# A GNN megakernel on one core: one product of the first spreading stage moved from GpSimd to VectorE, and the all-nodes stage's instructions in another order

## The chip, the cores and the metric

One core of a Trainium2 chip runs the whole program. The metric is the device time of one execution in microseconds (us). The kernel before takes 2720.85 us, the median of 3 runs (2716.64 to 2722.42).

## The reference

Node features x (50000 x 64) pass through four graph layers over 25000 edges that are sorted by destination. Each layer is `x = x + layer(relu(layernorm(x)))`. Cut to what matters here:

```python
h = relu(layernorm(x)); x = x + L0(h)     # per-relation sums of gathered rows, times weight[r]
h = relu(layernorm(x)); x = x + L1(h)     # mean over incoming edges, @W, elu, then batch norm over all nodes:
#   out = (h - mu) * rsqrt(var + eps) * gamma + beta    =  a * h + c   (a, c: one number per channel)
h = relu(layernorm(x)); x = x + L2(h)     # attention over incoming edges
h = relu(layernorm(x)); x = x + L3(h)     # mean, min, max, std over incoming edges, then a gated unit (GRU):
#   r = sigmoid(ir + hr); z = sigmoid(iz + hz); n = tanh(i_n + r * h_n); out = (1 - z) * n + z * h
```

A node with no incoming edge gets only `c` from L1 and only a constant part from L3, so the kernel computes all 50000 nodes once as if they had no edge (the all-nodes stage, straight from x to out) and then overwrites the rows of nodes that are a destination.

## The kernel before, in words

The edges are cut into NPAIR = 25 pairs of 1024. XD and HH hold for every pair a 128 x 512 float32 block in on-chip memory: the destination rows, and the layer's kept values. The instruction streams of the engines are written out by hand, with semaphores; each engine runs its stream in order. There is no planner: the order of the calls in each engine's `body` is the schedule.

**First spreading stage** (`spread("s2", make_z=True)`, lines 1432 to 1618). It runs over the pairs from the last to the first, 25 rounds. Round i does this:
- GpSimd, `offset(i)`: the product ZT = HH * AB (line 1439, a of the batch norm; ZT is the one buffer XG[0]), then the sum XD = XD + ZT (line 1442), the semaphore "z".
- SyncE, `copy(i)`: waits for z, writes the XD block to HBM (line 1472) and copies it to the buffer Y[k] (line 1473); after it the flags of the pair are loaded (`lasts`, `flags`, line 871, two DMAs each).
- TensorE turns Y (line 1560), ScalarE adds c (line 1512), TensorE subtracts the mean (1567), ScalarE squares (1516), TensorE averages the squares (1573), ScalarE takes logarithm and exponential (1522, 1524): the norm's scale.
- GpSimd, `mask(i)`: the scale times the flags of last edges (line 1452).
- VectorE: relu and product (line 1602), then two scans against the edge order (line 1612), each followed by a copy of the carry (line 1614). ScalarE, `keep(i)`, copies the result into HH (line 1529).

The engines run ahead of one another by the order inside `body(i)`: GpSimd issues mask(i+1) and then offset(i+5); SyncE copy(i+5), lasts(i+4), flags(i+4); TensorE turn(i+4), centre(i+3), variance(i+2); ScalarE keep(i-1), offset(i+4), square(i+3), rstd(i+2). The first five offset calls stand ahead of mask(0). The same function without `make_z` runs again later ("s3").

**All-nodes stage** (lines 1930 to 2196). 50 units of 1000 nodes, 125 partitions by 8 rows. Unit i passes through: load (SyncE), `biased` (GpSimd, line 2004: x + c), `centre` (VectorE, 2134 and 2136), `square` (ScalarE, 2042), `variance` (VectorE, 2141), `roots` (ScalarE for two units at once, with a function table load ahead of it at line 72 and one behind it at line 2077, and 2047, 2050 between them), `normal` (VectorE, 2145), `turn` (TensorE, 2091), `ht` (ScalarE, 2031), `gates` (TensorE, lines 2099 to 2102: r, hn, z, in), `gate_r` (ScalarE, 2035), `reset` (VectorE, 2151), `finish` (TensorE, 2106), the tanh (ScalarE, 2069), h - n (VectorE, 2183), z(h - n) (VectorE, 2186), `combine` (GpSimd, 2011), `back` (TensorE, 2113), `output` (VectorE, 2158), `store` (SyncE). `gate_z` is line 2039. `back(i)` waits until `output(i-1)` has read its one PSUM bank. GpSimd also issues two indirect DMAs per unit in the first 40 units (line 2015), rows for the stage that follows.

## Time and profile before

| | |
|---|---|
| median of 3 runs | 2720.85 us |
| the profiled execution | 2720.15 us, its span 2718.5 us |
| busy | TensorE 69%, VectorE 73%, ScalarE 36%, GpSimd 58% of the span |
| first spreading stage | from 1014 to about 1191 us |
| all-nodes stage | from 1761 to about 2135 us |
| mean granted TensorE clock, whole run | 0.849 of full speed |

Times are microseconds from the start of the span. PE is TensorE's matmul, DVE VectorE, ACT ScalarE, POOL GpSimd, SPq SyncE's DMA queue. L1439 is line 1439 of the kernel. A row of the timeline gives the start, the duration, engine, line and operation, output and inputs by name, the shape, and in brackets how long the engine had been idle and what it waited for. A duration holds also the time in which an instruction that was issued could not proceed.

### The profile page before, as it was taken

To read this page: it belongs to the slowest core of one execution; us is meant where nothing else is said; L and a number is where in the kernel's file an instruction comes from. 1 tells how busy PE (TensorE), PEld (TensorE's weight loads), DVE (VectorE), ACT (ScalarE), POOL (GpSimd) and SP (SyncE) were. 2 spreads that over 40 slices of the span, in tenths; PEclk is the share of its full clock that TensorE was granted. 3 is DMA by queue.
4 is the path that set the end of the run, shared out by engine and by line. 5 is a ranking of instruction groups with operands and counts; after the bars stand their busy time and mean duration, and the time that the engine had idled before them with its cause. 6 is when DMAs were issued, how large, how long until landed. Compare 5 with 4: busy or idle time off the path is not lost. (4 is left out here: it accounts for less than half of the span.)

```text
span 2718.5 us, 27152 instructions
## 1 busy us (share of the span) xinstructions
PE 1887.3 (69%) x5928; PEld 939.8 (35%) x5928; DVE 1975.1 (73%) x3542; ACT 987.0 (36%) x1677; POOL 1583.0 (58%) x1463
## 2 busy tenths in 40 slices
PE   2459999996666654426555126467878699999895
PEld 1324444443444432212221112134434244443342
DVE  6948778775888864655554675879998588887773
ACT  0000000000111123434544005556666467776563
POOL 3656666774655536657774222356665247777775
PEclk9969999998777767767777557789999799999997
DMA  2124444443211213311111333222222445554441
GB/s 71 28 77 114 131 133 114 133 133 73 50 48 48 48 25 117 116 60 24 25 26 22 105 127 117 91 66 85 84 79 73 109 126 146 148 144 146 124 135 43
DMA packets 154298, 242.29 MB, mean 89 GB/s; under 512 B 45017, under 2 KB 72900, under 8 KB 153381
## 3 DMA queue, kind: packets, MB, share of 16 engines
q1 hardware_dynamic: 111870, 203.58, 24.1%
q0 software_dynamic: 38400, 37.35, 7.5%
q10 hardware_dynamic: 3958, 0.63, 0.1%
q8 instruction: 20, 0.33, 0.1%
q14 instruction: 50, 0.41, 0.0%
HBM read 183.38 MB, written 66.71 MB: 92 GB/s over the span
## 5 line engine op out<-in xcount | busy, mean ns | idle before, releaser
L1148 POOL DMA_INDIRECT G<-ta,ST x400 | 395.4, 989 | 220.0 <-issue 113.1
L1033 PE MATMUL ps<-big,W0S 128*128 128x512 f32 x800 | 353.9, 596 | 7.5 <-DVE big L1073 7.5
L2245 POOL DMA_INDIRECT out_dram<-XG,SCT x200 | 245.6, 1228 | 104.1 <-issue 104.1
L890 ACT ACTIVATE SQ<-XC 128x512 f32<-128x512 f32 x100 | 63.0, 630 | 538.5 <-DVE XC L885 538.5
L970 POOL DMA_INDIRECT G<-in_x_dram,ST x200 | 197.7, 989 | 88.1 <-issue 64.4
L1033 PEld LDWEIGHTS ps<-big,W0S 128*128 128x128 f32 x800 | 149.2, 191 | 177.7 <-issue 169.8
L919 DVE TENSOR_TENSOR_SCAN S<-FL,CR,ps 64x512 f32<-64x512 bf16 x100 | 127.7, 1277 | 91.8 <-PE ps L1056 89.9
L2238 POOL DMA_INDIRECT XD<-tb,ST x120 | 140.7, 1172 | 90.6 <-ACT ST L1142 54.6
L1153 PE MATMUL ps<-ident,H 128*128 128x128 f32 x300 | 60.9, 337 | 189.8 <-DVE H L906 186.8
L72 ACT ACT_TABLE_LOAD x57 | 73.1, 1283 | 318.8 <-PEq L68 314.8
L978 POOL DMA_INDIRECT XG<-in_x_dram,ST x136 | 137.7, 1012 | 77.9 <-issue 46.0
L1452 POOL TENSOR_TENSOR H<-G,big 128x512 f32<-128x512 f32 x50 | 70.1, 1402 | 151.7 <-ACT G L1524 143.9
L1612 DVE TENSOR_TENSOR_SCAN big<-big,CR,H 64x512 f32<-64x512 bf16 x100 | 152.5, 1525 | 7.2 <-DVE H L1602 1.5
L1073 DVE SCALAR_TENSOR_TENSOR big<-TY,cols,ps 128x512 f32<-128x512 bf16 x200 | 135.8, 742 | 0.0
L1236 PE MATMUL ps<-WHERE,big 128*128 128x196 bf16 x800 | 106.6, 306 | 40.0 <-DVE big L1275 34.7
L1560 PE MATMUL ps<-ident,Y 128*128 128x128 f32 x200 | 41.5, 344 | 133.2 <-DMA Y<-XD 133.1
L2011 POOL TENSOR_TENSOR XD<-XD 128x500 f32<-128x500 f32 x50 | 62.2, 1244 | 122.9 <-DVE XD L2186 122.9
L1153 PEld LDWEIGHTS ps<-ident,H 128*128 128x128 f32 x300 | 39.8, 168 | 240.9 <-DVE H L906 238.3
L1236 PEld LDWEIGHTS ps<-WHERE,big 128*128 128x128 bf16 x800 | 90.2, 121 | 52.0 <-issue 34.5
L1602 DVE SCALAR_TENSOR_TENSOR H<-ps,H 128x512 f32<-128x512 f32 x50 | 34.6, 692 | 97.3 <-POOL H L1452 93.7
L1670 POOL TENSOR_TENSOR big<-HH,big 128x512 f32<-128x512 f32 x25 | 33.6, 1343 | 119.7 <-DVE CR L921 56.6
L1282 DVE SCALAR_TENSOR_TENSOR big<-big,ps 128x196 bf16<-128x196 f32 x200 | 72.0, 416 | 38.8 <-PE ps L1236 33.8
(454 smaller groups left out, 4972.0 us busy)
## 6 DMA issues: line engine op xcount, KB each, us to landing
ta<-XD SPq DMA_DIRECT2D x50, 256.0 KB
Y<-XD SPq DMA_DIRECT2D x50, 256.0 KB, 2.4
W0S<-ew_d SPq DMA_DIRECT2D x25, 512.0 KB
TY<-rcnt_d SPq DMA_DIRECT2D x25, 512.0 KB
ta<-in_x_dram SPq DMA_DIRECT2D x25, 500.0 KB, 5.5
tb<-in_x_dram SPq DMA_DIRECT2D x25, 500.0 KB, 6.2
G<-in_x_dram SPq DMA_DIRECT2D x50, 224.0 KB
out_dram<-XG SPq DMA_DIRECT2D x50, 224.0 KB
```

The costliest lines, as they stand in the source:

```text
L72: nc.scalar.preload_act_table_set("natural_log_exp_and_others")
L919: nc.vector.tensor_tensor_scan(out[q, :], flags[q, :], data[q, :], carry[q, 0:1], ALU.mult, ALU.add).then_inc(sem(name), 1)
L970: nc.gpsimd.indirect_dma_start(G[k][:, c, :], None, x, bass.IndirectOffsetOnAxis(ap=ST[k][:, 0, c:c + 1], axis=0)).then_inc(sem(f"l0 src l ...
L978: nc.gpsimd.indirect_dma_start(XG[k][:, c, :], None, x, bass.IndirectOffsetOnAxis(ap=ST[k][:, 1, c:c + 1], axis=0)).then_inc(sem(f"l0 dst ...
L1033: ins = nc.tensor.matmul(PS[2 + 2 * h + m][:], W0S[:, g, 2 * m:2 * m + 2, :].rearrange("p l o -> p (l o)"), MASKED[h][g], start=(g == 0), ...
L1073: nc.vector.scalar_tensor_tensor(out=MASKED[h][g], in0=TY[k][:, 0, h * 512:(h + 1) * 512], scalar=col(C_G0 + g), in1=PS[h][:], op0=ALU.is_ ...
L1148: nc.gpsimd.indirect_dma_start(G[k][:, c, :], None, table, bass.IndirectOffsetOnAxis(ap=ST[k][:, 0, c:c + 1], axis=0)).then_inc(sem(f"{nam ...
L1153: ins = nc.tensor.transpose(out[:, j * P:(j + 1) * P], hrow(k, j), ident[:])
L1236: ins = nc.tensor.matmul(PS[LOOK[c % 4]][:, 0:HIN], HOT[k][:, a, at:at + P], WHERE[:, n, a * HIN:(a + 1) * HIN], start=(a + n == 0), stop= ...
L1612: nc.vector.tensor_tensor_scan(out[q, ::-1], RUNS[j][q, ::-1], HM[k][q, ::-1], CR[q, 0:1], ALU.mult, ALU.add).then_inc(sem(name + " spread ...
L2238: nc.gpsimd.indirect_dma_start(G3[k][:, c, :], None, tb, bass.IndirectOffsetOnAxis(ap=ST[k][:, 0, c:c + 1], axis=0)).then_inc(sem(f"l3 lan ...
L2245: nc.gpsimd.indirect_dma_start(out, bass.IndirectOffsetOnAxis(ap=SCT[:, k, c:c + 1], axis=0), ROW[k][:, c, :], None, bounds_check=N - 1, o ...
```

## The change

The product HH * AB goes to VectorE (`scaled`), into two buffers ZT[0] and ZT[1], and GpSimd waits for it before its sum; scaled(i) itself waits until the sum of round i-2 is done. Five `scaled` calls stand ahead of VectorE's loop; in `body(i)` scaled(i+5) comes last, behind the scans. GpSimd's order (mask(i+1), then the sum i+5) stays. GpSimd no longer waits for its own sum.

In the all-nodes stage the order of four engines changes, with no instruction added or removed: GpSimd does combine(i) ahead of biased(i+6); ScalarE in unit i does tanh(i), gate_r(i+1), gate_z(i+1), ht(i+2), in odd units the tables and roots(i+3), and square(i+5); TensorE issues gates(i+1) ahead of turn(i+2), with the waits for z and n just ahead of the matmuls that need them; VectorE does normal(i+2), h - n, z(h - n), reset(i+1), output(i-2), variance(i+4), centre(i+5).

```diff
--- before.py
+++ after.py
@@ -1433,14 +1433,12 @@
             with nc.Block() as block:
                 @block.gpsimd
                 def _(pool):
-                    def offset(i):
+                    def offset(i, k):
                         down = i * -1 + (NPAIR - 1)
                         xd = rows(XD[:, bass.ds(down * 512, 512)])
-                        nc.gpsimd.tensor_tensor(ZT[:], rows(HH[:, bass.ds(down * 512, 512)]), bcd(AB[:]), ALU.mult).then_inc(sem(name + " ah"), 1)
                         pool.wait_ge(sem(name + " ah"), i + 1)
                         pool.sem_inc(sem(name + " pool turn"), 1)
-                        nc.gpsimd.tensor_tensor(xd, xd, ZT[:], ALU.add).then_inc(sem(name + " z"), 1)
-                        pool.wait_ge(sem(name + " z"), i + 1)
+                        nc.gpsimd.tensor_tensor(xd, xd, ZT[k][:], ALU.add).then_inc(sem(name + " z"), 1)
 
                     def mask(i, m, j):
                         k = j % 2
@@ -1452,14 +1450,14 @@
                         nc.gpsimd.tensor_tensor(RSM[k], LV[k], LS[j], ALU.mult).then_inc(sem(name + " masked"), 1)
                     if make_z:
                         for i in range(5):
-                            offset(i)
+                            offset(i, i % 2)
                     mask(0, 0, 0)
 
                     def body(i, n, m, j):
                         if exists(i + 1):
                             mask(i + 1, m + (j + 1) // 4, (j + 1) % 4)
                         if make_z and exists(i + 5):
-                            offset(i + 5)
+                            offset(i + 5, (j + 1) % 2)
                     quads(pool, body, first=4, peel=4)
 
                 @block.sync
@@ -1593,8 +1591,16 @@
 
                 @block.vector
                 def _(dve):
+                    def scaled(i, k):
+                        down = i * -1 + (NPAIR - 1)
+                        if not (isinstance(i, int) and i < 2):
+                            dve.wait_ge(sem(name + " z"), i - 1)
+                        nc.vector.tensor_tensor(ZT[k][:], rows(HH[:, bass.ds(down * 512, 512)]), bcd(AB[:]), ALU.mult).then_inc(sem(name + " ah"), 1)
                     nc.vector.memset(CR[:], 0.0).then_inc(sem(name + " carry clear"), 1)
                     dve.wait_ge(sem(name + " carry clear"), 1)
+                    if make_z:
+                        for i in range(5):
+                            scaled(i, i % 2)
 
                     def body(i, n, m, j):
                         k = j % 2
@@ -1613,8 +1619,10 @@
                             dve.wait_ge(sem(name + " spread"), 4 * i + 2 * u + 1)
                             nc.vector.tensor_copy(CR[o, 0:1], out[q, 0:1]).then_inc(sem(name + " spread"), 1)
                             dve.wait_ge(sem(name + " spread"), 4 * i + 2 * u + 2)
+                        if make_z and exists(i + 5):
+                            scaled(i + 5, (j + 1) % 2)
                     quads(dve, body, first=4, peel=4)
-        ZT = XG[0]
+        ZT = XG
         spread("s2", make_z=True)
 
         stage_over()
@@ -2016,9 +2024,9 @@
                 for i in range(6):
                     biased(i, i // 2, i)
                 for i in range(UNITS):
+                    combine(i, i % 2)
                     if unit_exists(i + 6):
                         biased(i + 6, i // 2 + 3, (i + 6) % CYCLE)
-                    combine(i, i % 2)
                     for q in range(2 * i, 2 * i + 2):
                         if q < 8 * len(AHEAD):
                             ahead(q)
@@ -2053,13 +2061,12 @@
                     square(i, i % 2, i)
                 roots(0, 0)
                 roots(2, 2)
-                square(4, 0, 0)
                 ht(0, 0)
                 ht(1, 1)
                 nc.scalar.preload_act_table_set("sigmoid_and_others")
                 gate_r(0, 0)
                 gate_z(0, 0)
-                square(5, 1, 1)
+                square(4, 0, 0)
 
                 def body(i, n, j):
                     k = j % 2
@@ -2067,18 +2074,17 @@
                     if not (isinstance(i, int) and i < 2):
                         act.wait_ge(sem("d f"), i - 1)
                     nc.scalar.activation(ND[k], PS[7][:, 0:DW], ACT.Tanh, bias=col(C_DIN)).then_inc(sem("d n"), 1)
+                    if unit_exists(i + 1):
+                        gate_r(i + 1, 1 - k)
+                        gate_z(i + 1, 1 - k)
                     if unit_exists(i + 2):
                         ht(i + 2, (j + 2) % 4)
-                    if unit_exists(i + 1):
-                        gate_r(i + 1, 1 - k)
-                    if k == 0 and unit_exists(i + 4):
+                    if k == 1 and unit_exists(i + 3):
                         load_log_exp(act)
-                        roots(i + 4, j % 4)
+                        roots(i + 3, (j + 3) % 4)
                         nc.scalar.preload_act_table_set("sigmoid_and_others")
-                    if unit_exists(i + 1):
-                        gate_z(i + 1, 1 - k)
-                    if unit_exists(i + 6):
-                        square(i + 6, k, (j + 6) % 4)
+                    if unit_exists(i + 5):
+                        square(i + 5, 1 - k, (j + 5) % 4)
                 units(act, body)
 
             @block.tensor
@@ -2093,12 +2099,13 @@
 
                 def gates(i, j):
                     pe.wait_ge(sem("d ht"), i + 1)
+                    nc.tensor.matmul(PS[5][:, 0:DW], bd["dr"][:], HTD[j], start=True, stop=True).then_inc(sem("d gate r"), 1)
+                    nc.tensor.matmul(PS[6][:, 0:DW], bd["hn"][:], HTD[j], start=True, stop=True).then_inc(sem("d hn"), 1)
                     if not (isinstance(i, int) and i == 0):
                         pe.wait_ge(sem("d z"), i)
+                    nc.tensor.matmul(PS[4][:, 0:DW], bd["dz"][:], HTD[j], start=True, stop=True).then_inc(sem("d gate z"), 1)
+                    if not (isinstance(i, int) and i == 0):
                         pe.wait_ge(sem("d n"), i)
-                    nc.tensor.matmul(PS[5][:, 0:DW], bd["dr"][:], HTD[j], start=True, stop=True).then_inc(sem("d gate r"), 1)
-                    nc.tensor.matmul(PS[6][:, 0:DW], bd["hn"][:], HTD[j], start=True, stop=True).then_inc(sem("d hn"), 1)
-                    nc.tensor.matmul(PS[4][:, 0:DW], bd["dz"][:], HTD[j], start=True, stop=True).then_inc(sem("d gate z"), 1)
                     nc.tensor.matmul(PS[7][:, 0:DW], bd["din"][:], HTD[j], start=True, stop=False)
 
                 def finish(i):
@@ -2118,10 +2125,10 @@
 
                 def body(i, n, j):
                     finish(i)
+                    if unit_exists(i + 1):
+                        gates(i + 1, (j + 1) % 4)
                     if unit_exists(i + 2):
                         turn(i + 2, j % 2)
-                    if unit_exists(i + 1):
-                        gates(i + 1, (j + 1) % 4)
                     if began(i - 1):
                         back(i - 1, 1 - j % 2)
                 units(pe, body)
@@ -2164,19 +2171,12 @@
                 normal(0, 0, 0)
                 normal(1, 1, 1)
                 centre(4, 0, 4)
-                variance(4, 0, 0)
                 reset(0, 0)
-                normal(2, 0, 2)
-                centre(5, 1, 5)
 
                 def body(i, n, j):
                     k = j % 2
-                    if began(i - 2):
-                        output(i - 2, n - 1, k, (j + 6) % CYCLE)
-                    if unit_exists(i + 5):
-                        variance(i + 5, 1 - k, (j + 5) % 4)
-                    if unit_exists(i + 3):
-                        normal(i + 3, 1 - k, (j + 3) % 4)
+                    if unit_exists(i + 2):
+                        normal(i + 2, k, (j + 2) % 4)
                     dve.wait_ge(sem("d n"), i + 1)
                     if not (isinstance(i, int) and i < 2):
                         dve.wait_ge(sem("d f"), i - 1)
@@ -2186,8 +2186,12 @@
                     nc.vector.tensor_tensor(FD0[k], FD0[k], ZD[k], ALU.mult).then_inc(sem("d z(h - n)"), 1)
                     if unit_exists(i + 1):
                         reset(i + 1, 1 - k)
-                    if unit_exists(i + 6):
-                        centre(i + 6, (j + 6) % 4, (j + 6) % CYCLE)
+                    if began(i - 2):
+                        output(i - 2, n - 1, k, (j + 6) % CYCLE)
+                    if unit_exists(i + 4):
+                        variance(i + 4, k, j % 4)
+                    if unit_exists(i + 5):
+                        centre(i + 5, (j + 5) % 4, (j + 5) % CYCLE)
                 units(dve, body)
                 output(UNITS - 2, UNITS // 2 - 1, 0, (UNITS - 2) % CYCLE)
                 output(UNITS - 1, UNITS // 2 - 1, 1, (UNITS - 1) % CYCLE)
```

## Rows read from the trace of the kernel before

**Rows 1.** Busy time by stretch: loop of the first spreading stage, all-nodes stage (us, PEclk, DMA share, GB/s)

```profile
1075.00:1168.00 93.00, 45.74 (x111) 20.97 (x112) 58.86 (x67) 40.88 (x68) 60.95 (x41) 0.74 0.33 118
1790.00:2120.00 330.00, 266.20 (x859) 135.03 (x857) 297.43 (x372) 217.60 (x376) 201.87 (x171) 0.99 0.27 76
```

**Rows 2.** Timeline of two rounds of the first spreading stage (all engines, rows chosen)

```profile
1125.96 1.15 POOL L1452 TENSOR_TENSOR H<-G,big 128x512 f32<-128x512 f32 x1 [3.74 <-ACT G L1524]
...
1127.08 1.26 POOL L1439 TENSOR_TENSOR XG<-HH,AB 128x512 f32<-128x512 f32 x1
1127.15 0.69 DVE L1602 SCALAR_TENSOR_TENSOR H<-ps,H 128x512 f32<-128x512 f32 x1 [3.67 <-POOL H L1452]
1127.93 1.49 DVE L1612 TENSOR_TENSOR_SCAN big<-big,CR,H 64x512 f32<-64x512 bf16 x1
...
1128.59 1.90 POOL L1442 TENSOR_TENSOR XD<-XD,XG 128x512 f32 x1 [0.25 <-POOL XG L1439]
...
1129.64 1.92 DVE L1612 TENSOR_TENSOR_SCAN big<-big,CR,H 64x512 f32<-64x512 bf16 x1
...
1131.28 0.54 SPq L1473 DMA_DIRECT2D Y<-XD  x1
...
1133.70 1.12 PE L1560 MATMUL ps<-ident,Y 128*128 128x128 f32 x4 [5.85 <-DMA Y<-XD]
...
1139.06 0.66 PE L1560 MATMUL ps<-ident,Y 128*128 128x128 f32 x4 [1.11 <-DMA Y<-XD]
...
1139.62 1.16 POOL L1452 TENSOR_TENSOR H<-G,big 128x512 f32<-128x512 f32 x1 [3.74 <-ACT G L1524]
...
1142.20 0.63 ACT L1524 ACTIVATE G<-G 128x512 f32<-128x512 f32 x1
```

**Rows 3.** Groups of instructions by line and shape: busy us, mean ns | idle before

```profile
L880 DVE TENSOR_TENSOR Y<-XD,CB 128x512 f32<-128x512 f32 x25 | 17.1, 683 | 0.0
...
L2042 ACT ACTIVATE SQ<-XC 128x512 f32<-128x512 f32 x26 | 16.3, 625 | 32.6 <-DVE XC L2136 32.6
```

**Rows 4.** Timeline, a scan near the end of the later spreading stage

```profile
1757.56 1.28 DVE L1612 TENSOR_TENSOR_SCAN big<-big,CR,H 64x512 f32<-64x512 bf16 x1
```

**Rows 5.** Timeline, SyncE's second copy at the start of the first spreading stage

```profile
1020.46 0.51 SPq L1473 DMA_DIRECT2D Y<-XD  x1
```

**Rows 6.** Timeline of the all-nodes stage: gates(3), gates(45), one waiting normal

```profile
1805.51 1.08 PE L2099 MATMUL ps<-big,BEFORE 128*128 128x500 f32 x2 [0.43 <-ACT XD L2069]
...
1938.13 2.29 DVE L2145 SCALAR_TENSOR_TENSOR H<-XC,big 128x512 f32<-128x512 f32 x1
...
2097.01 1.08 PE L2099 MATMUL ps<-big,BEFORE 128*128 128x500 f32 x2 [0.43 <-ACT XD L2069]
```

**Rows 7.** Timeline of the all-nodes stage near its end (rows chosen)

```profile
2085.99 0.68 DVE L2186 TENSOR_TENSOR XD<-XD,big 128x500 f32<-128x500 f32 x1
...
2086.59 0.73 DVE L2151 SCALAR_TENSOR_TENSOR S<-ps,cols,big 128x500 f32<-128x500 f32 x1
...
2098.82 1.28 ACT L72 ACT_TABLE_LOAD   x1
...
2102.16 0.68 ACT L2039 ACTIVATE big<-ps,cols 128x500 f32<-128x500 f32 x1
...
2107.41 1.00 PE L2106 MATMUL ps<-S,ident 128*128 128x500 f32 x2
...
2108.25 0.59 PE L2091 MATMUL ps<-ident,H 125*128 125x125 f32 x4
...
2108.45 0.68 ACT L2069 ACTIVATE XD<-ps,cols 128x500 f32<-128x500 f32 x1 [1.44 <-PE ps L2106]
...
2109.28 1.08 PE L2099 MATMUL ps<-big,BEFORE 128*128 128x500 f32 x2 [0.43 <-ACT XD L2069]
...
2109.95 0.68 DVE L2186 TENSOR_TENSOR XD<-XD,big 128x500 f32<-128x500 f32 x1
...
2113.14 1.00 PE L2106 MATMUL ps<-S,ident 128*128 128x500 f32 x2
```

## What the change was predicted to do

> **What bounds the kernel now.** I first read the busy time by stretch, to know how full the engines are in the two stages that are touched. In the first spreading stage no engine is full: in 93 us GpSimd is busy for 61 and VectorE for 59, and the granted TensorE clock is 0.74 of full speed. In the all-nodes stage VectorE is busy for 297 of 330 us [rows 1]. So the first is bound by a chain, the second by an engine or by what makes its instructions long.
>
> Then the timeline of two rounds of the spreading stage [rows 2]. Follow one loop of waits: mask at 1125.96, 1.12 us later the product, 1.51 later the sum, which ends at 1130.49, then 0.79 until the copy to Y is issued, 2.42 until TensorE can turn it, 5.92 until the next mask at 1139.62: in all 13.66 us. The rows between are ScalarE's and TensorE's in their written order. ScalarE issues offset(i+4) ahead of rstd(i+2), so mask(i) releases the block i+4, and that one stands ahead of the scale of mask(i+2). The loop therefore passes two rounds: **6.83 us a round**. The other of the two rounds is turned at 1139.06 and its exponential is issued at 1142.20 and takes 0.63, so from turn to a possible mask it needs about 4.0 instead of 5.9: the clock. The four transposes take 1.12 us at the low level (1.2 GHz) after 5.85 us of idle and 0.66 at the high one (2.4 GHz) after 1.11.
>
> The second thing in these rows: scans and GpSimd instructions lengthen each other. A scan alone takes 1.28 [rows 4]. Here the scan issued at 1127.93 takes 1.49 and ends 1.08 after the product ended; the sum issued at 1128.59 ends 1.07 after that scan; the next scan ends 1.07 after the sum [rows 2]. Each waits for the whole of the other. The Trainium skill ("SBUF — State Buffer", "SBUF: two separate sides") calls this an exclusive lock on a port pair that a VectorE instruction with two SBUF inputs and a GpSimd instruction share. The trace agrees with it: 1.07 to 1.08 us from one end to the next, three times.
>
> In the all-nodes stage the same shows as a `normal` of 2.29 instead of 0.68 us; 42 units pass from gates(3) to gates(45) in 291.5 us [rows 6]: 6.94 a unit, **13.88 a pair**.
>
> **Part one: the product goes to VectorE.** Off GpSimd: 25 instructions of 1.26, and with the gap 1.51 of the loop. On VectorE: 25 of 0.68, the row of the same shape with a broadcast operand [rows 3]. The trace has no such product behind scans; its bounds are 0.68 and 2.29, the length of a VectorE instruction of this kind that was held by GpSimd [rows 6]. I take 0.68 plus 0.1, since GpSimd has at most the mask left to hold it with. The first-loop sum becomes 13.66 - 1.51 = 12.15, and the sum itself shrinks from 1.90 to about 1.4, because it now starts with the instruction at line 1602, which holds nothing up, and no longer in a scan: **11.65 for two rounds, 5.8 a round**, if TensorE stays at the low level in one of the two.
>
> Is there another limit? The new wait: behind sum i+5 on GpSimd stands mask(i+2), and the sum waits for VectorE's whole round i. Per round VectorE: 0.78 from line 1602 to the first scan; that scan held by the sum (issued 0.2 after the product, ends at 1.46, the scan 1.08 later: 2.54); carry to 2.72; the second scan held by the mask to 3.48 and ending at 4.56; carry 4.73; product to 5.5. So **VectorE's round is 5.5**, near the 5.8. In its own loop of three rounds (mask, scans, product, sum, copy, turn, scale, next mask but two) the sum is 1.2 + 5.3 + 1.4 + 0.8 + 2.4 + 4.0 or 5.9 = 15.1 or 17.0: 5.0 or 5.7 a round. With the three together I take **5.7**. SyncE's queue: three issues a round and their pieces, under 4 us, fit. Twenty rounds carry a product in the loop: 20 x (6.83 - 5.7) = 22.6 us. At the start copy(1) was issued at 1020.46 [rows 5] after two products and two sums in a row; it now comes about 1.5 earlier, and the eight flag issues and copy(2) behind it with it; the first sum in the loop comes 0.8 earlier again. Part one: **-25 us**.
>
> GpSimd's dropped wait for its own sum costs and gives nothing: the next instruction is in order behind it, and waits for its own inputs.
>
> **Part two: the all-nodes order.** Combine ahead of biased puts GpSimd's two long instructions under VectorE's reset, output, variance and the reduction of centre, which read PSUM or one input; then the up to 1.6 us (2.29 - 0.68) for which `normal` or h - n is held in a unit today vanish. By VectorE's eight instructions of about 0.65 a unit would be 5.3. TensorE needs as much: 0.84 for finish, 0.59 for turn, 3.86 for four gates and back [rows 7], 5.3.
>
> But two things do not get that fast. First, in odd units ScalarE holds the table block, 3.34 us from load to gate_z in today's order [rows 7], now between ht and the next tanh. Second, output(i-2) now stands behind reset(i+1), and TensorE's back(i-1), which stands ahead of finish(i+1), waits for it. The loop from finish of an odd unit to finish two units on: finish 0.84, four gates 3.36, turn to ht 0.79, ht 0.58, table block 3.34, square 0.55 (it takes 0.63 [rows 3], the next starts a little earlier), tanh to z(h - n) 1.50, to reset 0.60, to output 0.65, output 0.73 (as reset, which also reads PSUM), to back 0.05, back 0.46 [rows 7]: **13.45 a pair** against 13.88. 21 pairs: 9.0 us. The start gains about 1.5 (gates(1) no longer stand behind turn(2) and tanh(0)), the end loses as much (a table block in unit 45). Of the other moves: gates r and hn without the wait for z and n cost nothing, as HTD and the PSUM banks are free by then; DMAs of SyncE are issued by the same semaphores, later by less than a unit, with eight blocks of x loaded ahead; the indirect DMAs keep their place behind both. Part two: **-9 us**.
>
> Sum against the profiled execution (2720.15, as good as the median, 2720.85): 2720 - 25 - 9 = **2686 us**.
>
> **Rivals.**
> A. *The order is faster than my chain*: if back is not held by output, finish follows reset by 0.78 and the pair is 13.45 - 1.89 + 0.78 = 12.34: 21 x 1.54 = 32 us instead of 9, 2663 us. For: the wait is felt only where output is late. Against: the semaphore is in the code, and output behind reset.
> B. *The all-nodes stage stands still*: the square waits for centre, now last on VectorE, and tanh stands behind the square; with the chain above a unit a little longer, 13.9 a pair. Only part one is left, 2695 us. For: in even units the square does come 1.0 us after the tanh is ready.
> C. *The clock stays low in both rounds, or the copy lands later because transfers are denser*: 6.1 to 6.3 a round, part one 13 us, 2698. For: TensorE idles 5.85 us before it falls now, and would idle near 3 in each round.
> D. *Slower.* In every round of the spreading stage the two engines hold one another in turn: product held by the mask, sum by the product, scan by the sum. If the product costs its upper bound, 2.29, and the scans stay at today's 1.49 and 1.92, VectorE's round is 0.78 + 1.49 + 1.92 + 2.29 + 0.5 for carries and gaps = 7.0, and 0.8 more because the sum now comes ahead of the first scan and not inside it: 7.8. It decides from 6.83 on: 20 x 1.0 = +20, with my all-nodes stage 2731. Against: the holding times, 2 x 1.08 + 1.16 + 1.26 + 0.68, add up to 5.3. The Trainium skill ("GPSIMD Engine Reference", "Key points") has GpSimd contend with every VectorE instruction of two SBUF inputs, which the product is: by that rule the move relieves GpSimd, but not what both share.
> E. *It does not do what it says*: excluded but for a part; both edits are plain.
>
> **How the numbers follow.** Mine 0.55, A 0.12, B 0.15, C 0.12, D 0.06. A measurement of this kernel can tell about 0.2%, 5.4 us. Faster by more than that: all but D and tails, 0.91; same 0.04; slower 0.05. The range takes in C below its worst (2706) and most of A (2664).
>
> **What would show it.** Masks 5.5 to 5.9 us apart in the spreading stage instead of 6.8, evenly spaced; scans mostly 1.28, the sum 1.3 to 1.5; VectorE's product 0.7. In the all-nodes stage `normal` and h - n at 0.68 throughout, VectorE idle ahead of h - n in every other unit by about 1.5 us, TensorE's back waiting for output. I am wrong on part one if masks stay over 6.3 apart, and on part two if a pair takes 12.4 or 14.

## The result, and the profile after

The changed kernel takes **2692.93 us** (median of 5 runs, 2692.04 to 2694.47), the kernel before 2716.64 us on the same chip (5 runs, 2715.94 to 2722.42): a ratio of 0.9905, interval 0.9893 to 0.9916 (the quotient of the two medians is 0.9913). The profiled execution's span is 2692.8 us. Forecast: 2686.0, range 2664 to 2706, faster with 0.91. The forecast started from 2720; with these five runs the kernel before is at 2716.64, so the fall of 34 us that was forecast stands against 24 by the medians and 26 by the ratio and by the two profiled spans.

First, where the 25.7 us between the two spans are. I took the start of the same instruction in both traces: first a mask that a product precedes, the mask twenty rounds on, the first gather of the next stage, the first `biased`, the first DMA behind the all-nodes stage.

| landmark | before | after | gained so far |
|---|---|---|---|
| mask(1) | 1043.02 | 1041.25 | 1.8 |
| mask(21) | 1180.49 | 1161.00 | 19.5 |
| first gather of the next stage (line 1148) | 1202.63 | 1185.15 | 17.5 |
| first `biased` | 1764.59 | 1745.07 | 19.5 |
| first DMA behind the all-nodes stage | 2136.89 | 2109.17 | 27.7 |
| end | 2718.5 | 2692.8 | 25.7 |

The spreading stage gained 17.5 us (forecast 25), the all-nodes stage 8.2 (forecast 9); 2.0 came and went in stages that the change does not touch. The tail of the spreading stage, from mask(21) on, takes 2.0 more than before.

The two stretches by engine, as in [rows 1], in the changed kernel (us from:to, length, busy time and instructions of PE, PEld, DVE, ACT, POOL, the granted clock, the DMA share, GB/s):

```profile
1075.00:1155.00 80.00, 51.08 (x107) 21.09 (x105) 68.56 (x81) 42.08 (x68) 33.95 (x27) 0.70 0.39 132
1765.00:2085.00 320.00, 260.18 (x838) 129.98 (x838) 240.40 (x369) 217.76 (x375) 198.99 (x171) 0.98 0.27 77
```

VectorE is now busy for 86% of the first stretch (68.56 of 80), GpSimd for 42%. In the second VectorE is down from 90% to 75% though it issues the same instructions. And the granted clock of the first has not risen: 0.70.

The groups of the first spreading stage (busy time, mean ns of one, idle time before them):

```profile
L1618 DVE TENSOR_TENSOR_SCAN big<-big,CR,H 64x512 f32<-64x512 bf16 x50 | 76.5, 1529 | 3.6 <-DVE H L1608 0.8
L1450 POOL TENSOR_TENSOR H<-G,big 128x512 f32<-128x512 f32 x25 | 35.5, 1422 | 74.9 <-ACT G L1522 71.4 <-DVE XG L1598 3.5
L1441 POOL TENSOR_TENSOR XD<-XD,XG 128x512 f32 (+1 forms) x25 | 32.1, 1288 | 48.3 <-DVE XG L1598 48.3
L1598 DVE TENSOR_TENSOR XG<-HH,AB 128x512 f32<-128x512 f32 x25 | 24.8, 998 | 5.8 <-DVE CR L1620 3.3 <-POOL XD L1441 2.3
```

The sum is no longer held (1288 ns, before 1784), as forecast. The product costs 998 ns in the mean, not 780. The mask is still held: 1422 ns in the mean, where it takes 1.15 us alone (the row at 1120.38 below). That is what it was before:

```profile
L1452 POOL TENSOR_TENSOR H<-G,big 128x512 f32<-128x512 f32 x25 | 35.2, 1407 | 57.8 <-ACT G L1524 54.5 <-POOL XD L1442 3.3
```

The scans take 1529 ns in the mean, before 1648; 25 of the 50 are at their 1.28 (before 8), where the prediction expected most. Now two rounds of the timeline, as in [rows 2]:

```profile
1107.96 0.69 DVE L1598 TENSOR_TENSOR XG<-HH,AB 128x512 f32<-128x512 f32 x1 [0.18 <-DVE CR L1620]
1108.03 1.63 POOL L1450 TENSOR_TENSOR H<-G,big 128x512 f32<-128x512 f32 x1 [3.01 <-ACT G L1522]
1109.63 1.26 POOL L1441 TENSOR_TENSOR XD<-XD,XG 128x512 f32 x1
1111.65 0.54 SPq L1471 DMA_DIRECT2D Y<-XD  x1
1112.20 1.28 DVE L1618 TENSOR_TENSOR_SCAN big<-big,CR,H 64x512 f32<-64x512 bf16 x1
1112.26 2.17 POOL L1450 TENSOR_TENSOR H<-G,big 128x512 f32<-128x512 f32 x1 [1.36 <-ACT G L1522]
1113.92 1.05 DVE L1598 TENSOR_TENSOR XG<-HH,AB 128x512 f32<-128x512 f32 x1 [0.27 <-DVE CR L1620]
1114.13 1.11 PE L1558 MATMUL ps<-ident,Y 128*128 128x128 f32 x4 [3.56 <-DMA Y<-XD]
1115.04 1.92 PE L1565 MATMUL ps<-XC,W0S 128*128 128x512 f32 x2
1115.28 1.27 POOL L1441 TENSOR_TENSOR XD<-XD,XG 128x512 f32 x1 [0.86 <-DVE XG L1598]
1115.66 1.97 DVE L1618 TENSOR_TENSOR_SCAN big<-big,CR,H 64x512 f32<-64x512 bf16 x1
1117.34 0.54 SPq L1471 DMA_DIRECT2D Y<-XD  x1
1119.76 1.12 PE L1558 MATMUL ps<-ident,Y 128*128 128x128 f32 x4 [1.10 <-DMA Y<-XD]
1120.38 1.15 POOL L1450 TENSOR_TENSOR H<-G,big 128x512 f32<-128x512 f32 x1 [3.83 <-ACT G L1522]
```

Follow the prediction's loop. From the mask at 1108.03 it is 2.86 to the end of the sum (1110.89), 0.76 to the copy, 2.48 to the turn, and **6.25** from there to the mask at 1120.38: 12.35 for two rounds, where 11.65 was forecast. From the mask at 1112.26 it is 4.29 to the end of the sum, 0.79, 2.42, and 5.76 to the next mask but one (1125.52): 13.26; the two loops behind these take 11.07 and 10.49. In the loop from 1112.26 the sum waits 0.86 for the product, which stands behind both scans and is itself held for 0.4 by the mask; the mask was held by the scan. And the clock changes from loop to loop: the four transposes take 1.11 in the one and 1.12 in the other, but 0.66 in the loops behind them (turns at 1125.92 and 1131.95). So four loops are too few; here is the mean over twenty of them, from mask(1) to mask(20), each with the next mask but one as its end:

| two rounds, us | forecast | before | changed |
|---|---|---|---|
| mask to the end of the sum | 2.5 | 4.89 | 3.44 |
| from there to the turn | 3.2 | 3.14 | 3.13 |
| turn to the next mask but one | 5.9 | 5.57 | 5.51 |
| sum | 11.65 | 13.59 | 12.09 |

One term is longer than forecast, and it is the first. The last is a little shorter: it takes 4.1 us in three of the twenty loops and 4.9 to 6.3 in the others. 19 of the 20 masks that end a loop wait for ScalarE's exponential, so this chain still sets the pace. Over twenty rounds (mask(1) to mask(21)) the round is 5.99 us against 6.87. The masks are not evenly spaced, as the prediction had it, but 4.1 to 9.0 us apart.

The all-nodes stage, one pair of units, beside [rows 6, 7]:

```profile
1906.41 0.68 DVE L2183 TENSOR_TENSOR XD<-big,XD 128x500 f32<-128x500 f32 x1 [1.96 <-ACT XD L2076]
1908.44 0.68 DVE L2165 TENSOR_TENSOR XG<-ps,XD 125x512 f32<-125x512 f32 x1
1909.27 0.67 PE L2120 MATMUL ps<-ident,XD 128*125 128x128 f32 x4 [1.30 <-DVE XG L2165]
1909.78 1.00 PE L2113 MATMUL ps<-S,ident 128*128 128x500 f32 x2
1911.03 0.68 DVE L2152 SCALAR_TENSOR_TENSOR H<-big 128x512 f32<-128x512 f32 x1
1912.37 0.68 DVE L2183 TENSOR_TENSOR XD<-big,XD 128x500 f32<-128x500 f32 x1 [0.66 <-ACT XD L2076]
1913.97 0.59 PE L2097 MATMUL ps<-ident,H 125*128 125x125 f32 x4
1914.60 0.59 ACT L2039 ACTIVATE big<-ps 128x500 f32<-128x500 f32 x1 [0.59 <-PE ps L2097]
1915.21 1.28 ACT L72 ACT_TABLE_LOAD   x1
1915.23 0.67 PE L2120 MATMUL ps<-ident,XD 128*125 128x128 f32 x4 [0.67 <-DVE XG L2165]
1918.55 0.63 ACT L2050 ACTIVATE SQ<-big 128x512 f32<-128x512 f32 x1
1919.08 0.66 ACT L2076 ACTIVATE XD<-ps,cols 128x500 f32<-128x500 f32 x1
1919.77 0.68 DVE L2183 TENSOR_TENSOR XD<-big,XD 128x500 f32<-128x500 f32 x1 [1.96 <-ACT XD L2076]
```

`normal` (L2152) and h - n (L2183) take 0.68, VectorE waits 1.96 for the tanh in every other unit, and TensorE's back (L2120) waits for output (L2165) in both, as the prediction said. Its chain can be followed: finish (L2113) at 1909.78, turn (L2097) at 1913.97 behind the gates, ht at 1914.60, the table block from 1915.21 to the square at 1918.55, the tanh at 1919.08. From h - n to h - n two units on: **13.36** us, forecast 13.45. But the pair is not that long everywhere. From h - n of unit 3 to that of unit 45 it is 286.2 us, 13.63 a pair (before: 289.1, most pairs 14.03 and the last three 12.66, 12.53 and 11.64). In three places a pair takes 14.5 to 15. One of them:

```profile
1853.80 1.19 PE L2120 MATMUL ps<-ident,XD 128*125 128x128 f32 x4 [1.30 <-DVE XG L2165]
1854.79 1.87 PE L2113 MATMUL ps<-S,ident 128*128 128x500 f32 x2
1856.45 1.35 PE L2102 MATMUL ps<-big,BEFORE 128*128 128x500 f32 x2
```

The first two are the instructions of 1909.27 and 1909.78, where they take 0.67 and 1.00; the third takes 1.00 elsewhere. The clock fell for some 3 us behind a wait for output, one that at 1909.27 is as long and costs nothing (the granted clock is 0.91 of full speed in the mean of the 20 us from 1850, of those from 1950 and of those from 2030, 1.00 in all others up to 2085).

The end of the old stage shows something that the prediction could have used. GpSimd issues its last two indirect DMAs in unit 39, the second at 2071.20, and behind them `biased` comes where it holds VectorE less. The pair from h - n of unit 41 to that of 43 takes 12.53 instead of 14.03; its one long instruction is a `normal` of 1.28, where the pairs ahead have one of 2.30 and an h - n of 2.03. The run of the spreading part alone, which keeps the old order, has 12.53 there too. So the old order, with little held, is faster than the new one's 13.36. No run isolates this: with the indirect DMAs goes their traffic too.

So of the stage's 8.2 us only 2.9 lie between units 3 and 45; 4.8 lie ahead of them (49.8 against 45.0 us from the first `biased` to h - n of unit 3) and 0.6 behind.

### The profile page after: what moved, and what is told of

Same layout as the page of the kernel before. It is cut to its first block and busy times, and to the rows that moved or that the text cites. A ratio compares the mean times of both kernels' runs of the same rounds, so it can differ in the third digit from the quotient of the medians.

```text
span 2692.8 us, 27102 instructions
## 1 busy us (share of the span) xinstructions
PE 1895.9 (70%) x5928; PEld 938.5 (35%) x5928; DVE 1938.6 (72%) x3567; ACT 987.9 (37%) x1677; POOL 1533.8 (57%) x1438
## 5 line engine op out<-in xcount | busy, mean ns | idle before, releaser
L1618 DVE TENSOR_TENSOR_SCAN big<-big,CR,H 64x512 f32<-64x512 bf16 x100 | 147.0, 1470 | 7.2 <-DVE H L1608 1.5
L2023 POOL DMA_INDIRECT XD<-tb,IX x80 | 87.3, 1092 | 18.0 <-issue 12.8
```

The source lines that it names most:

```text
L1618: nc.vector.tensor_tensor_scan(out[q, ::-1], RUNS[j][q, ::-1], HM[k][q, ::-1], CR[q, 0:1], ALU.mult, ALU.add).then_inc(sem(name + " spread ...
L2023: nc.gpsimd.indirect_dma_start(t[:, c, :], None, tb, bass.IndirectOffsetOnAxis(ap=IX[:, i * 8 + c:i * 8 + c + 1], axis=0)).then_inc(sem("a ...
```

## The experiments

Each comes with the ratio to the kernel before, run beside it on the same chip; 0.001 is 2.7 us. The changed kernel stands at 0.9905.

### The two parts alone

The first has the changed spreading stage and the old all-nodes stage, the second the reverse (the diff's parts as they are).

> The change's spreading part alone; the all-nodes stage as before. My theory (the two parts add up, and the trace of after shows the mask one round every 5.99 us instead of 6.87, the later rounds 2 us worse): the time falls by 17 to 19 us against before, 0.9935. Rival (the all-nodes order gave everything that my sum was short of, the spreading part only moves a wait): under 8 us. Second rival (the parts hinder each other, so alone each gives more): over 23 us.

> The all-nodes order alone; the spreading stage as before. My theory (a pair of units takes 13.4 us instead of 13.88, the loop over the table block and the output): 7 to 10 us less than before, ratio 0.997, and the pairs in its trace as in the changed kernel. Rival (the order only shifts the waits): within 3 us of before.

Measured: spreading alone 2705.47 us, ratio 0.9940 (0.9927 to 0.9954), 16 us off; all-nodes alone 2712.18, 0.9970 (0.9959 to 0.9981), 8 off. The first lies a little under the 17 to 19 that were expected, the second within its 7 to 10. The two add up to the whole within the intervals, and each is worth what its landmarks say. So the miss against the forecast lies in part one.

### The GpSimd swap without the rest

To the kernel before, nothing but this:

```diff
+                    combine(i, i % 2)
...
                         biased(i + 6, i // 2 + 3, (i + 6) % CYCLE)
-                    combine(i, i % 2)
```

> The kernel before, with one move of the change alone: GpSimd's combine(i) ahead of biased(i+6). Theory (biased held VectorE's normal or h - n for up to 1.6 us a unit, and VectorE was the bound): VectorE's held instructions vanish and the pair goes from 13.88 to about 12.5 us, 20 to 30 us less than before, which is more than the whole new order gave (8 us), because the rest of the new order puts output into the loop. Rival (the holding was hidden, the gain came from the moves on ScalarE and TensorE): within 4 us of before.

Measured: 2744.91 us, **1.0089** (1.0075 to 1.0102), 24.5 us slower. Both expectations fell. Its timeline in the all-nodes stage:

```profile
1942.72 1.24 POOL L2011 TENSOR_TENSOR XD<-XD 128x500 f32<-128x500 f32 x1 [2.65 <-DVE XD L2186]
1943.92 1.27 POOL L2004 TENSOR_TENSOR XD<-G,CB 128x512 f32<-128x512 f32 x1
1945.22 0.69 DVE L2134 TENSOR_REDUCE big<-XD 128x8 f32<-128x512 f32 x1 [2.00 <-POOL XD L2004]
1946.67 0.63 ACT L2042 ACTIVATE SQ<-big 128x512 f32<-128x512 f32 x1 [0.31 <-DVE big L2136]
1947.93 0.68 DVE L2145 SCALAR_TENSOR_TENSOR H<-XC,big 128x512 f32<-128x512 f32 x1
1948.01 1.08 PE L2099 MATMUL ps<-big,BEFORE 128*128 128x500 f32 x2 [2.18 <-ACT XD L2069]
1948.53 0.67 DVE L2183 TENSOR_TENSOR XD<-big,XD 128x500 f32<-128x500 f32 x1
```

The held instructions are gone (`normal` 0.68, h - n 0.67). But in the old order of VectorE centre(i+6) stands right behind reset(i+1), and it needs biased(i+6), which now stands behind combine(i), which waits for z(h - n) of i. VectorE waits 2.00 for it in each unit; the square stands behind centre, the tanh behind the square, TensorE's gates(i+1) behind the tanh. The pair takes 14.95. The granted clock in the stage is 0.92 (1790 to 2120 us) where it was 0.99, so a part of the loss may be the clock's. In the whole change centre comes last on VectorE and one unit nearer, and there the swap does no such harm. Whether it helps there was not tried: no run has the new order without the swap, nor the moves on ScalarE, TensorE and VectorE one by one.

### Output first, and the square out of the way

The changed kernel with output(i-2) at the head of VectorE's unit:

```diff
+                    if began(i - 2):
+                        output(i - 2, n - 1, k, (j + 6) % CYCLE)
                     if unit_exists(i + 2):
                         normal(i + 2, k, (j + 2) % 4)
...
-                    if began(i - 2):
-                        output(i - 2, n - 1, k, (j + 6) % CYCLE)
```

> The changed kernel, with output(i-2) as the first instruction of VectorE's unit instead of behind reset(i+1); nothing else differs. My theory (back(i-1), and with it finish(i+1), waits for output, so that output and back stand in the loop that sets the pace): a pair goes from 13.4 to about 12.3 us, 21 to 25 us less than the changed kernel, ratio to before 0.982 to 0.984, and TensorE no longer waits for output. Rival (the pace is set by VectorE's own work or by ScalarE's table block with whatever follows, back only happens to be last): the same time as the changed kernel within 4 us.

Measured: 2669.27 us, 0.9818 (0.9805 to 0.9831), 24 us below the changed kernel. All pairs but the last take 12.71 or 12.72: 266.4 us from unit 3 to 45. Of the 19.8 us gained there, 21 x (13.36 - 12.72) = 13.4 are the shorter pair, nearly all the rest is that no pair is lengthened by a fall of the clock any more. The time came as expected, partly by luck: the pair was to be 12.3, and the falls of the clock were not in the sum. TensorE waits for output nowhere in these units, so the mechanism is shown. What is late next:

```profile
1899.62 1.27 POOL L2012 TENSOR_TENSOR XD<-G,CB 128x512 f32<-128x512 f32 x1
1900.07 1.36 DVE L2143 SCALAR_TENSOR_TENSOR XC<-big,XD 128x512 f32<-128x512 f32 x1
1901.47 0.63 ACT L2050 ACTIVATE SQ<-XC 128x512 f32<-128x512 f32 x1 [2.55 <-DVE XC L2143]
1902.01 0.66 ACT L2076 ACTIVATE XD<-ps,cols 128x500 f32<-128x500 f32 x1
```

`biased` holds centre (1.36 instead of 0.78), the square waits 2.55 for centre, and the tanh stands behind the square: rival B's mechanism. (The changed kernel has the same wait of 2.55 at 1911.14, off the chain that sets its pace.) So the next kernel issues square(i+4) right behind tanh(i) instead of square(i+5) at the end of ScalarE's unit.

> The kernel of e3_output_first, with square(i+4) behind tanh(i) instead of square(i+5) last in ScalarE's unit. Theory (in e3 the square waits for centre and the tanh stands behind it in even units, 12.7 us a pair): the tanh of both units starts as soon as its sum is there, a pair goes to about 11.7 us, 18 to 23 us less than e3, 2647 to 2651 us. Rival (the table block sets the pair whatever stands around it): within 5 us of e3.

Measured: 2652.51 us, 0.9750 (0.9737 to 0.9763), 17 us below the one before it by the medians, 18.5 by the ratios; nearly all pairs take 11.74 or 11.75, as expected.

### The spreading stage: clock, product's place, VectorE's room

Four edits to the changed kernel. The product early, in VectorE's block:

```diff
                 def body(i, n, m, j):
                     k = j % 2
+                    if make_z and exists(i + 5):
+                        scaled(i + 5, (j + 1) % 2)
                     dve.wait_ge(sem(name + " masked"), i + 1)
...
-                    if make_z and exists(i + 5):
-                        scaled(i + 5, (j + 1) % 2)
```

> The changed kernel, with the product of round i+5 ahead of VectorE's wait for mask(i) instead of behind the scans of round i. Theory (the two-round loop over mask, sum, copy, turn and the scale sets the pace, at a low TensorE clock): GpSimd's waits for the product (48 us in 15 times in all) vanish, and the time falls by less than 4 us. Rival (the loop of three rounds over the product sets it): 8 us less or more.

Matmuls for the clock, written where the transposes then overwrite them:

```diff
-                    pe.wait_ge(sem(f"{name} copied {k}"), 16 * n + 16)
                     if not (isinstance(i, int) and i < 2):
                         pe.wait_ge(sem(name + " y"), i - 1)
+                        if make_z:
+                            for _ in range(6):
+                                nc.tensor.matmul(PS[k][:, 0:P], ident[:], ident[:], start=True, stop=True)
+                    pe.wait_ge(sem(f"{name} copied {k}"), 16 * n + 16)
```

> The changed kernel; in the first spreading stage TensorE issues six matmuls of ident by ident (128 columns each) into the turn's own PSUM bank while it would wait for the copy to Y, and the transposes overwrite them. Theory (most rounds are slow because TensorE is at 1.2 GHz after each wait: granted clock 0.70 in the loop): the clock there rises above 0.85, a round falls from 5.99 to 5.5 us, 6 to 10 us less than the changed kernel. Rival (VectorE and the pair of ports it shares with GpSimd set the round): the clock rises, the time stays within 3 us, or grows by the filler.

The product's cost doubled, without and with those matmuls:

```diff
+                        nc.vector.tensor_tensor(rows(big[7][:, k * 512:(k + 1) * 512]), rows(HH[...]), bcd(AB[:]), ALU.mult)
                         nc.vector.tensor_tensor(ZT[k][:], rows(HH[...]), bcd(AB[:]), ALU.mult).then_inc(sem(name + " ah"), 1)
```

> The changed kernel with one more VectorE instruction per round of the first spreading stage: the same product once more, into a buffer that nobody reads, just ahead of the real one. It doubles the cost that the change moved. Theory (the changed kernel's rounds of 5.99 us are set by the chain through the copy, the turn and the scale at the low clock, and VectorE has about 0.4 us to spare in each): 20 x (0.7 - 0.4) = 6 us more than the changed kernel, 2699 us, 2696 to 2702. Rival (VectorE with its held instructions sets the round already): 20 x 0.7 to 20 x 1.1 = 14 to 22 us more, 2707 to 2715. Second rival (VectorE has over 1 us to spare, only the clock sets the round): within 3 us of 2693.

> The kernel with six more matmuls ahead of the wait for the copy, and with the second product too. With the granted clock at 0.92 in the loop and rounds of 5.65 us the theory has VectorE set the round (busy for 74 of 80 us), so the whole instruction shows: 20 x 0.7 to 20 x 1.1 = 14 to 22 us more than 2689, 2703 to 2711. Rival (the chain still sets the round, at the high clock too): under 6 us more, below 2695.

Then the early product on top of output first and the moved square, and last the same with the matmuls:

> The kernel of e6_square_after_tanh with e4's product ahead of the mask. If the stages are independent, 2 to 5 us less than e6: 2643 to 2648 us, ratio to before 0.973. If the parts hinder each other, not below e6.

> The fastest version so far with six more matmuls ahead of the wait for the copy in the first spreading stage. If VectorE's round is the floor there and the product's early place has already taken what the clock could give, it comes within 3 us of 2648. Rival (clock and place of the product add up): 2641 to 2645.

Measured (a round is from mask(1) to mask(21) of the profiled execution, divided by 20; the clock is that of 1075 to 1155 us; in the last row both are those of an execution of 2634.7 us, faster than the median):

| kernel | median us | ratio (interval) | round us | clock |
|---|---|---|---|---|
| changed | 2692.93 | 0.9905 (0.9893 to 0.9916) | 5.99 | 0.70 |
| product early | 2690.45 | 0.9898 (0.9883 to 0.9913) | 5.87 | 0.80 |
| more matmuls | 2689.29 | 0.9887 (0.9872 to 0.9902) | 5.86 | 0.92 |
| product twice | 2703.24 | 0.9936 (0.9921 to 0.9952) | 6.55 | 0.63 |
| product twice, more matmuls | 2698.91 | 0.9914 (0.9899 to 0.9929) | 6.40 | 0.85 |
| output first, square moved, product early | 2647.74 | 0.9734 (0.9721 to 0.9748) | 5.84 | 0.78 |
| the same, more matmuls | 2645.52 | 0.9713 (0.9691 to 0.9734) | 5.27 | 1.00 |

Neither the product's place nor the clock gives much alone (2.5 and 3.6 us, within what the intervals can tell). For the clock I had expected 6 to 10; the rival, that it rises and the time stays within 3 us, is nearer. The product's place did what its theory said, less than 4 us. A second product costs 10.3 us by the medians and 8.4 by the ratios, 0.56 a round, where one takes 0.68 to 1.41: between the two expectations of 6 and 14 to 22. So VectorE has little room in its round but some. At the higher clock a second product costs about as much (0.54 a round, 9.6 us by the medians, 7.3 by the ratios; the profiled execution was the slowest of its six, and the 5.65 a round in the expectation is 5.86 over all twenty rounds): neither the 14 to 22 us of the theory nor the rival's under 6. The expectation that VectorE alone sets the round there fell, and that it has no part in it too. The fastest but one, with the product early, took 4.8 us off the one before it (2 to 5 were expected), and the last came within 3 us of 2648 in the median, as if clock and place did not add up (but see its five times below).

The terms of the loop, as above (means of twenty, us), say why so little comes of each edit:

| two rounds | changed | product early | more matmuls | product twice | last row of the table |
|---|---|---|---|---|---|
| mask to the end of the sum | 3.44 | 3.25 | 4.11 | 4.38 | 3.19 |
| from there to the turn | 3.13 | 3.44 | 3.17 | 3.16 | 3.26 |
| turn to the next mask but one | 5.51 | 5.05 | 4.49 | 5.57 | 4.15 |

The higher clock takes 1.02 off the last term, and 0.67 of it comes back in the first, where the sum waits for the product. With the product early the sum waits for it nowhere in the loop, but is now held by the scan: 1792 ns in the mean instead of 1288.

The round of the doubled product shows why it shows at all:

```profile
1109.51 1.16 DVE L1598 TENSOR_TENSOR big<-HH,AB 128x512 f32<-128x512 f32 x1 [0.18 <-DVE CR L1621]
1110.59 0.68 DVE L1599 TENSOR_TENSOR XG<-HH,AB 128x512 f32<-128x512 f32 x1
1111.55 1.27 POOL L1441 TENSOR_TENSOR XD<-XD,XG 128x512 f32 x1 [1.44 <-DVE XG L1599]
1111.95 1.95 DVE L1619 TENSOR_TENSOR_SCAN big<-big,CR,H 64x512 f32<-64x512 bf16 x1
```

GpSimd stands idle for 1.44 until the product is there, and then the sum holds the scan. The lateness of the product is in the loop through the copy as well as in VectorE's own: of the 1.12 us that two rounds get longer, 0.94 are in the first term.

The last row of the table tells the most, with a caution. Its five runs fall on two levels, 2634.3 and 2634.7, and 2645.5 to 2648.0; the profiled one took 2634.7. In that one the clock holds, and from 1075 us on every round is nearly the same. Two rounds of it, and its row by engine:

```profile
1075.00:1155.00 80.00, 57.27 (x295) 38.06 (x294) 70.44 (x91) 49.17 (x81) 45.96 (x30) 1.00 0.45 149
```

```profile
1106.65 1.50 POOL L1450 TENSOR_TENSOR H<-G,big 128x512 f32<-128x512 f32 x1 [2.02 <-ACT G L1522]
1107.57 1.13 DVE L1601 TENSOR_TENSOR XG<-HH,AB 128x512 f32<-128x512 f32 x1 [0.18 <-DVE CR L1625]
1108.12 1.72 POOL L1441 TENSOR_TENSOR XD<-XD,XG 128x512 f32 x1
1109.39 1.52 DVE L1623 TENSOR_TENSOR_SCAN big<-big,CR,H 64x512 f32<-64x512 bf16 x1
1110.63 0.54 SPq L1471 DMA_DIRECT2D Y<-XD  x1
1113.05 0.66 PE L1561 MATMUL ps<-ident,Y 128*128 128x128 f32 x4 [1.54 <-DMA Y<-XD]
1117.09 1.48 POOL L1450 TENSOR_TENSOR H<-G,big 128x512 f32<-128x512 f32 x1 [2.05 <-ACT G L1522]
```

Mask to the end of the sum 3.19, to the copy 0.79, to the turn 2.42, to the mask 4.04: 10.44 for two rounds, 5.22 a round. The prediction's own chain with its 4.0 for a round at the high level (2.4 GHz) in both rounds, and the product out of the way: only its 2.5 for the mask to the end of the sum is 3.19, because mask and sum are held. The twenty rounds take 105.35 us against 119.75 in the changed kernel: 14.4 off, where each edit alone took 2.4 or 2.5 off them. But that is the level of two runs in five. The other three are within 2.3 us of the 2647.7 of the same kernel without the matmuls. Of the 13.0 us between the two profiled spans 11.5 lie in the twenty rounds. The mean granted clock of the whole run is 0.859 in those two and 0.855 to 0.857 in the others, which would fit a clock that falls in this loop; no trace shows it, since only one of the five was profiled. What decides on which level a run falls was not found.

The Trainium skill ("TensorE: Matmul & The Clock Gate", Part 1) says that "the default state is throttled, and activity releases the throttle"; these rows agree with it: with x295 matmul records instead of x107 in the 80 us the clock is 1.00 instead of 0.70.

## Why the prediction was right, and where its sizes were off

**Part one, the loop: mis-sized.** The step "11.65 for two rounds, 5.8 a round" and the 5.7 taken from it. Measured 5.99: 20 x (6.87 - 5.99) = 17.7 us instead of 22.6. The term that was too short is mask to the end of the sum: 2.5 forecast, 3.44 measured in the mean of twenty loops, 2.4 to 5.5 in the single ones, because the mask is held by scan or product and the sum waits for a product at the end of VectorE's round. Turn to mask was taken at 5.9 and took 5.51, which hid 0.4 of the 0.9. So it was not rival C, although the clock is as low as it had it (0.70): a low clock in the pace-setting loop was in the forecast already. The wait for the product was in the prediction too, as a limit of 5.0 or 5.7 a round beside the chain; it was treated as another loop of fixed length, and not as something that adds to this one when the engines hold each other. With the product early the round is 5.87, with the higher clock 5.86, and with both 5.27, in the one execution that was profiled.

**Part one, the ends.** The head gained 1.8, forecast 2.3. The tail lost 2.0, which no step of the prediction had; the mask at 1168.24 waits 5.76 for the exponential behind the last copies. It wasn't tried by itself.

**Product and sum: the sum right, the product too cheap.** Sum 1.29 (said: 1.3 to 1.5). The product, taken at 0.78 between bounds of 0.68 and 2.29, costs 998 ns in the mean; that and the waits behind it are in the term above. The engines hold each other less than before, not more: scan, sum and product together are shorter, and the mask is as long as it was. Rival D, in which this makes the round 7.8, was right in that the product is held, and wrong in its size: its 2.29 never came (the longest single product in the trace took 1.74, at the start).

**Part two: right in sum, partly by luck.** The chain through the table block, output and back was right: 13.36 against 13.45, every instruction named stands in the trace in that order, and taking output out of it gave 24 us, the wait that rival A did without. Off were the terms around it. The old pair was 14.03 in most places (the prediction's 13.88 was a mean with three shorter ones in it), pairs lengthened by a fall of the clock make the mean 13.63, 21 x (13.63 - 13.36) = 5.7 us, and the start gained 4.8 and not 1.5. The end gained 0.6 where a loss of 1.5 was forecast. That these cancel to 8.2 for 9 is luck.

**That held instructions cost time before**, the prediction's reason why the order should help at all, is true of the old order (its pair of 12.53 once little is held, against 14.03; not isolated by a run), but removing them does not by itself shorten the stage. With the swap alone they vanish too, and the kernel is 24.5 us slower: VectorE's busy time in that stretch falls from 297 us [rows 1] to 229.66 of 330 while the stage gets longer. The prediction used the chain for its number and not the port time, which is why the number held.

## What to carry to other kernels

Where engines hold one another, VectorE's busy time says little: 0.7 us instructions that show as 2 us are waits. Write down the chain from a wait back to itself with every in-order neighbour in it, and price the change by that; then ask of each instruction in it whether it needs its place (output first and the square behind the tanh, both free, gave 24 and 17 us where the whole change gave 24 to 26). Work moved to another engine gives its full time only if it also comes early enough there: here the sum waited for it. And two edits that show 2.4 us each alone took 14 off the same stretch together in one profiled execution, but only two runs in five were that fast: try such edits together before dropping one, and run the pair often enough to see whether the gain stays.

## What was not expected of the hardware

- The clock of this loop did not rise with shorter gaps: TensorE's idle time ahead of the transposes went from 5.85 and 1.11 in turn [rows 2] to between 1.10 and 3.63, and the granted clock from 0.74 to 0.70. With six more matmuls a round it was 0.92, and 1.00 in the profiled execution of the version with the early product.
- A stage at 0.98 of the full clock still falls to the low level three times for about 3 us, each time behind a wait of 1.30 us that elsewhere did no harm, and loses about 5.7 us by it; with that wait gone (output first) the granted clock is 1.00 from 1790 to 2055 us and all pairs there are equal.
- Mask, product, sum and scan hold each other in a row: in the rows of the fastest execution above the product ends 0.55 after the mask, the sum 1.14 after the product, the scan 1.07 after the sum. The Trainium skill ("SBUF — State Buffer", "SBUF: two separate sides") describes one exclusive lock for both engines; the trace agrees with it.
